# A fused transformer block kernel: four of eight experts split in the second product, front work moved to ScalarE, expert sums moved to VectorE

## The chip, the cores and the metric

One core of one Trainium2 chip. The time is device microseconds of one launch, as the median of repeated runs. Engines in profile rows: PE is TensorE's matmul, PEld its weight load, DVE is VectorE, ACT is ScalarE, POOL is GpSimd, SP is SyncE, which issues DMAs.

## What is computed

4096 tokens of 128 channels (fp32) go through six steps with residuals: the 8-expert block, segment attention, the 8-expert block again, the 32-expert block, linear attention, the 32-expert block again.

```python
# 8-expert block, on a layernormed x, 2 of 8 experts a token; all 8 are computed
xn = layernorm(x) * ln_gamma + ln_beta
abel_out = gelu(xn @ abel_w + abel_b)
topw, topi = top_k(xn @ moe_gate_w + moe_gate_b, 2); topw = softmax(topw)
w_dense = sum(one_hot(topi, 8) * topw[..., None], axis=-2)
h = gelu(einsum('bsd,edh->ebsh', xn, ew1) + eb1)        # 128 -> 256
eo = einsum('ebsh,ehd->ebsd', h, ew2) + eb2             # 256 -> 128
moe_out = einsum('ebsd,bse->bsd', eo, w_dense)
for i in range(3): moe_out = moe_out @ expm(gens[i])
gate = sigmoid(concatenate([abel_out, moe_out]) @ gc_w + gc_b)
return x + abel_out * (1 - gate) + moe_out * gate
...
# 32-expert block: one expert a token
e = argmax(x @ router_w.T + router_b)
y = relu(relu(x @ w1[e] + b1[e]) @ w2[e] + b2[e])       # 128 -> 32 -> 128
```

## The kernel before

Everything stays in SBUF between the stages. A `setup` block loads and splits the weights and makes the product of the three matrix exponentials (`rotation`) by a Taylor sum and 18 squarings, TensorE and VectorE taking turns. Then six stage blocks run, each with one hand-written instruction order per engine; semaphores order the engines among each other, and the engines meet at the end of a block. A stage walks over 8 chunks of 512 tokens (4 tiles of 128).

**Split products.** A matrix product in full fp32 is done in one of two ways: one fp32 matmul (two instructions in a trace), or three fp32r matmuls, high x high, high x low, low x high, where the high part is the value rounded to fp32r and the low part the rest. In `ffn0_stage` (8 experts) the first product is split (L824: `xt_hi`, `xt_lo`, `ew1_hi`, `ew1_lo`), the second is fp32 (L834, `out_product`, on `hid` and `ew2`).

**A chunk of `ffn0_stage`.** TensorE runs, for expert e = 0 to 7, `hidden(e)` (two units of three matmuls), then `out_product(e - 2)` (LAG0 = 2; for e = 0 and 1 it is that of the chunk before). ScalarE does the Gelu of both units (`gelus`, L902), VectorE multiplies the output of expert e - 2 by its weights (`weigh`, L950) into `weighted`, and GpSimd adds that to `moe` (`add`, L1085). The weights per token come as rows through DRAM (`w_rows`), broadcast to `wide` by DMA.

**Slots.** Between the experts stand the small steps, by the table AT0: slot 2e comes behind `hidden(e)` (on VectorE ahead of `weigh(e - 2)`), slot 2e + 1 behind `out_product` or `weigh`. For the next chunk ("front work"): `moments`; on GpSimd `power_step` (variance to the power -1/2, L491, and the keep scale and shift, L497 to L502); `normed` (writes `xs`, L512); on TensorE `turn` (transposes `xs`, L525); `keep` (`xt`, L533) and `split` (`xt_hi`, `xt_lo`, L549 and L551); `logits` together with the `abel` product (L649); `route_pair` (route_first, L660 to L675, and `abel_bias`, L966); `route_weights` (route_second, L685 to L692, makes `one_a`); on TensorE `w_turn` (L620); on ScalarE `w_kept`. For the chunk before: `rot` (L856), `dots_abel` and `dots_moe` (L989, L994, L999), `difference` (L1004), `gate` on ScalarE, `mix` (L1011, L1015). For the chunk itself `keep_input` (`kept`, L974).

**`ffn1_stage` (32 experts).** Eight units of four experts. The routed expert is picked by a product: `chosen` (one-hot rows, L747) is transposed (L720) and kept as `chosen_t` (L727); `blocked_t`, made of it by VectorE (L755, `route_last`), times `block_expert` puts a very negative value on the hidden units of other experts and adds the bias; `chosen_t` times `b2_split` adds the second bias.

## Time and profile before

| | us |
|---|---|
| median of 3 runs | 961.16 |
| lowest, highest | 960.86, 961.82 |
| profiled execution | 956.26 |
| its span, first to last instruction | 954.5 |
| TensorE busy | 859.2 (90%) |
| VectorE busy | 674.7 (71%) |
| ScalarE busy | 367.2 (38%) |
| GpSimd busy | 280.9 (29%) |

Stages in the span: setup to 61 us, 8-expert stage to 297, attention to 380, 8-expert stage to 619, 32-expert stage to 748, attention to 822, 32-expert stage to the end. The mean granted TensorE clock is 0.976 of full speed. The profiled execution is shorter than the median; sums are made against it. Busy shares are averages over stages with different limits, so the stage is what to read. TensorE's matmuls overlap at their ends: 512 columns in fp32r show 0.4 us, but the next starts 0.23 later, so starts are to be subtracted, not lengths added.

### The profile page before, as it was taken

The page shows a single profiled execution, that of the slowest core. Times are in us where ns is not written, and L with a number is a line of the kernel's source. Part 1 is how long each engine was busy: PE and PEld are TensorE (multiplying, and loading weights), DVE is VectorE, ACT ScalarE, POOL GpSimd, SP SyncE. Part 2 cuts the span into 40 slices and gives each one's busy share as a digit, 9 for nine tenths or more (in the row PEclk, how much of TensorE's full clock was granted, in tenths as well). Part 3 has the DMA queues.
Part 4 walks back from the last instruction along what each step waited for, and adds up shares of the span by engine and source line. Part 5 has one row for each costly group of instructions (what it writes and reads, how often), then busy time and mean ns, then how long its engine had stood idle before and what let it go on. Part 6 is the DMA issues. An engine that isn't in the chain of part 4 may idle for free. (4 is left out here: it accounts for less than half of the span.)

```text
span 954.5 us, 14576 instructions
## 1 busy us (share of the span) xinstructions
PE 859.2 (90%) x3803; PEld 601.7 (63%) x3803; DVE 674.7 (71%) x2291; ACT 367.2 (38%) x611; POOL 280.9 (29%) x343
## 2 busy tenths in 40 slices
PE   3889999999996886999999999799999777799998
PEld 3776656556564665665565666477777437677776
DVE  4966767767667796477676777677777694768784
ACT  1224443444442452434444434233333357133333
POOL 3514344444333242244443443210101344110000
PEclk9999999999997898999999999999999998999999
DMA  7022022222120000222210222000000000000001
GB/s 255 25 90 87 27 67 89 89 89 64 34 80 3 1 0 1 89 89 89 90 63 29 85 89 90 0 1 1 0 0 0 0 1 1 1 12 11 22 11 34
DMA packets 25613, 43.15 MB, mean 45 GB/s; under 512 B 2721, under 2 KB 7265, under 8 KB 25314
## 3 DMA queue, kind: packets, MB, share of 16 engines
q1 hardware_dynamic: 25570, 42.64, 13.9%
q8 instruction: 19, 0.31, 0.1%
q14 instruction: 24, 0.20, 0.1%
HBM read 40.20 MB, written 2.36 MB: 45 GB/s over the span
## 5 line engine op out<-in xcount | busy, mean ns | idle before, releaser
L902 ACT ACTIVATE room<-bank,cols 128x512 f32<-128x512 f32 x256 | 171.7, 687 | 202.8 <-PE bank L824 201.8
L834 PE MATMUL bank<-room,ew 128*128 128x512 f32 x512 | 240.2, 593 | 0.0
L1085 POOL TENSOR_TENSOR room<-room 128x512 f32<-128x512 f32 x108 | 138.2, 1279 | 264.7 <-DVE room L950 264.7
L824 PE MATMUL bank<-xt_hi,ew_hi 128*128 128x512 f32 x256 | 146.4, 572 | 1.7 <-PEq L1314 1.1
L834 PEld LDWEIGHTS bank<-room,ew 128*128 128x128 f32 x512 | 93.6, 190 | 70.6 <-issue 63.1
L950 DVE SCALAR_TENSOR_TENSOR room<-bank,cols,room 128x512 f32<-128x512 f32 x128 | 95.4, 746 | 47.1 <-PE bank L834 45.1
L1229 DVE SCALAR_TENSOR_TENSOR hid_lo<-bank,hid_hi 128x512 fp32r<-128x512 f32 x128 | 86.7, 687 | 52.9 <-ACT hid_hi L1201 52.0
L1201 ACT ACTIVATE hid_hi<-bank 128x512 fp32r<-128x512 f32 x128 | 76.3, 596 | 115.7 <-PE bank L1144 114.4
L824 PE MATMUL bank<-xt_hi,ew_lo 128*128 128x512 f32 x256 | 102.4, 400 | 0.0
L824 PE MATMUL bank<-xt_lo,ew_hi 128*128 128x512 f32 x256 | 101.9, 398 | 0.0
L512 DVE TENSOR_SCALAR xs<-x,moments,r_std 128x128 f32 (+1 forms) x192 | 78.3, 468 | 30.5 <-POOL keep_shift L502 25.7
L484 POOL TENSOR_SCALAR powed<-moments 128x4 f32<-128x4 f32 x48 | 10.9, 227 | 286.3 <-DVE moments L472 284.3
L824 PEld LDWEIGHTS bank<-xt_hi,ew_hi 128*128 128x128 f32 x256 | 48.9, 191 | 34.3 <-issue 28.2
L824 PEld LDWEIGHTS bank<-xt_lo,ew_hi 128*128 128x128 f32 x256 | 49.2, 192 | 32.0 <-issue 25.8
L491 POOL TENSOR_TENSOR r_std<-powed,neg_half 128x4 f32<-128x4 f32 (+1 forms) x48 | 64.8, 1350 | 4.0
L1141 PE MATMUL bank<-blocked_t,block_expert 128*128 128x512 f32 x128 | 55.1, 431 | 5.4 <-PEq L794 3.8
L824 PEld LDWEIGHTS bank<-xt_hi,ew_lo 128*128 128x128 f32 x256 | 48.4, 189 | 11.2
L1154 PE MATMUL bank<-hid_hi,w_hi 128*128 128x512 f32 x128 | 53.3, 416 | 0.0
L1144 PE MATMUL bank<-xt_hi,w_lo 128*128 128x512 f32 x128 | 51.0, 398 | 0.0
L1154 PE MATMUL bank<-hid_lo,w_hi 128*128 128x512 f32 x128 | 50.8, 397 | 0.0
L1144 PE MATMUL bank<-xt_hi,w_hi 128*128 128x512 f32 x128 | 50.8, 397 | 0.0
L1144 PE MATMUL bank<-xt_lo,w_hi 128*128 128x512 f32 x128 | 50.8, 397 | 0.0
(220 smaller groups left out, 1363.5 us busy)
## 6 DMA issues: line engine op xcount, KB each, us to landing
room<-w_rows_dram SPq DMA_DIRECT2D x128, 256.0 KB, 4.5
out<-x SPq DMA_DIRECT2D x8, 256.0 KB, 2.3
room<-in_ew SPq DMA_DIRECT2D x1, 1024.0 KB
ew<-in_ew SPq DMA_DIRECT2D x1, 1024.0 KB, 4.8
room<-in_w SPq DMA_DIRECT2D x2, 512.0 KB
mats<-in_mats SPq DMA_DIRECT2D x1, 596.0 KB, 5.3
rows<-in_rows SPq DMA_DIRECT2D x1, 340.5 KB, 4.0
w_rows_dram<-w_rows SPq DMA_DIRECT2D x16, 16.0 KB
```

The source lines that it names most:

```text
L491: nc.gpsimd.tensor_tensor(chip.r_std[:, p, 0:k, :], chip.powed[:, 0:k, :], chip.neg_half[:, 0:k * TPC].rearrange("p (a t) -> p a t", a=k), ...
L512: nc.vector.tensor_scalar(chip.xs[:, t, :].unsqueeze(1), chip.x[:, bass.ds(TPC * c + t, 1), :], chip.moments[:, p, t, 0:1], chip.r_std[:, ...
L824: last = nc.tensor.matmul(chip.bank[H[u % 4]][:], w[:, u, :], v[:, p, :], start=k == 0, stop=k == 2)
L834: last = nc.tensor.matmul(chip.bank[OUT[e % 2]][:], chip.ew2[:, u, :], hid[:, u % 8, :], start=j == 0, stop=j == HC - 1)
L902: nc.scalar.activation(hid[:, u % 8, :], chip.bank[H[u % 4]][:], ACT.Gelu, bias=chip.cols[:, COL["eb1"]][:, u:u + 1]).then_inc(gelu_done, 1)
L950: nc.vector.scalar_tensor_tensor(out=weighted[:, e % 2, :] if e else moe[:, p, :], in0=chip.bank[OUT[e % 2]][:], scalar=chip.cols[:, COL[" ...
L1085: nc.gpsimd.tensor_tensor(moe[:, p, :], moe[:, p, :], weighted[:, e % 2, :], ALU.add).then_inc(moe_added, 1)
L1141: nc.tensor.matmul(b[:], chip.block_expert[:, u, :], chip.blocked_t[:, p, :], start=True, stop=False)
L1144: last = nc.tensor.matmul(b[:], w[:, u, :], v[:, p, :], start=False, stop=k == 2)
L1154: last = nc.tensor.matmul(b[:], w[:, u, :], v[:, u, :], start=u == 0 and k == 0, stop=False)
L1201: nc.scalar.activation(chip.hid_hi[:, u, :], chip.bank[H[u % 4]][:], ACT.Relu).then_inc(hi_done, 1)
L1229: nc.vector.scalar_tensor_tensor(out=chip.hid_lo[:, u, :], in0=chip.bank[H[u % 4]][:], scalar=0.0, in1=chip.hid_hi[:, u, :].bitcast(F32), ...
```

## The change

1. **Split in the second product.** For experts 1, 3, 5 and 7 (SPLIT) `out_product` uses three fp32r matmuls for each of its two units. ScalarE rounds the Gelu's output to `hid_hi` (`high_parts`, behind slot 2e), VectorE makes `hid_lo` (`low`, behind weigh and sum). `ew2` of these experts is split in setup.
2. **Front work on ScalarE.** In all but the last chunk of a call ScalarE writes `xs` (an Identity with scale and bias from two columns that GpSimd makes in two further small steps), `xt` and `xt_hi`; VectorE keeps `xt_lo` (slot 7). `kept` is written by ScalarE in every chunk. The slots `rot`, `dots_moe` and `difference` go from 7 to 8, `mix` from 9 to 10, `route_pair` from 9 to 10.
3. **Sums on VectorE.** `add` moves from GpSimd to VectorE, one expert behind its `weigh`; `weighted` has four buffers. GpSimd keeps `power_step` alone.
4. **One selection tile.** `chosen` has 128 columns: 32 with "is another expert", 64 with the one-hot twice, two of ones. Its transpose serves both products; `blocked_t` and `route_last` go.

```diff
 E0, HC = 8, 2
+SPLIT = (1, 3, 5, 7)
...
 AT0 = dict(
-    rot=7, first_abel_mm=2, turn=6, logits=10, w_turn=14,
-    first_abel=5, abel=11, gate=10, pair=12, w_kept=15,
-    first_bias=4, dots_abel=2, dots_moe=7, difference=7, mix=9, keep_input=15, moments=1, normed=3, keep=4, split=6,
-    route_pair=9, route_weights=12,
-    power=0)
+    rot=8, first_abel_mm=2, turn=6, logits=10, w_turn=14,
+    first_abel=5, normed=4, keep=7, gate=9, pair=12, abel=13, w_kept=15, keep_input=15,
+    moments=0, dots_abel=2, first_bias=4, dots_moe=8, difference=8, low=7, mix=10, route_pair=10, route_weights=12)
...
+    def normed_by_scalar(self, act, c, p):
+        if known(c) != 0:
+            act.wait_ge(self.turned, n)
+        wait_alone(act, self.r_step, self.r_steps * n + 5, chip.sem("act_passed"))
+        for t in range(TPC):
+            nc.scalar.activation(chip.xs[:, t, :].unsqueeze(1), chip.x[:, bass.ds(TPC * c + t, 1), :], ACT.Identity,
+                                 bias=chip.norm_shift[:, p, t:t + 1], scale=chip.r_std[:, p, 1, t:t + 1]).then_inc(
+                                     self.xs_ready, 1)
...
             def out_product(c, e):
                 n = E0 * (base + c) + e
-                pe.wait_ge(gelu_done, HC * n + HC)
                 wait(pe, weighted_done, n - 1)
-                for j in range(HC):
-                    u = HC * e + j
-                    last = nc.tensor.matmul(chip.bank[OUT[e % 2]][:], chip.ew2[:, u, :], hid[:, u % 8, :],
-                                            start=j == 0, stop=j == HC - 1)
+                if e in SPLIT:
+                    i = HC * SPLIT.index(e)
+                    pe.wait_ge(lo_done, SPLITS * (base + c) + i + HC)
+                    k = 0
+                    for j in range(HC):
+                        for w, v in ((chip.ew2_hi, chip.hid_hi), (chip.ew2_hi, chip.hid_lo),
+                                     (chip.ew2_lo, chip.hid_hi)):
+                            last = nc.tensor.matmul(chip.bank[OUT[e % 2]][:], w[:, i + j, :], v[:, i + j, :],
+                                                    start=k == 0, stop=k == 5)
+                            k += 1
...
+            def high_parts(c, e):
+                wait(act, out_done, E0 * (base + c) + e - 7)
+                for j in range(HC):
+                    u = HC * e + j
+                    i = HC * SPLIT.index(e) + j
+                    act.wait_ge(gelu_done, U0 * (base + c) + u + 1)
+                    nc.scalar.activation(chip.hid_hi[:, i, :], hid[:, u % 8, :], ACT.Copy).then_inc(hi_done, 1)
...
+            def add(c, p, e):
+                if e == 0:
+                    return
+                dve.wait_ge(weighted_done, E0 * (base + c) + e + 1)
+                wait(dve, moe_added, (E0 - 1) * (base + c) + e - 1)
+                nc.vector.tensor_tensor(moe[:, p, :], moe[:, p, :], weighted[:, e % WEIGHTED, :], ALU.add).then_inc(
+                    moe_added, 1)
...
+            def low(c, e):
+                for j in range(HC):
+                    i = HC * SPLIT.index(e) + j
+                    dve.wait_ge(hi_done, SPLITS * (base + c) + i + 1)
+                    nc.vector.tensor_tensor(chip.hid_lo[:, i, :], hid[:, (HC * e + j) % 8, :],
+                                            chip.hid_hi[:, i, :].bitcast(F32), ALU.subtract).then_inc(lo_done, 1)
...
                     between(2 * e, c, p)
                     if e >= LAG:
                         weigh(c, p, e - LAG)
+                        if e > LAG:
+                            add(c, p, e - LAG - 1)
+                        elif known(c) != 0:
+                            add(c - 1, 1 - p, E0 - 1)
                     elif known(c) != 0:
                         weigh(c - 1, 1 - p, e - LAG + E0)
+                        add(c - 1, 1 - p, e - LAG - 1 + E0)
+                    if e in SPLIT:
+                        low(c, e)
                     between(2 * e + 1, c, p)
```

The order of the instructions, at three places. TensorE in the loop of the 8-expert stage, around one expert's second product; before (`hid` and `ew2` are the operands of L834):

```order
L824 MATMUL bank<-xt_hi,ew_lo 128x512
L830 ISA
L834 MATMUL bank<-room,ew 128x512 x2
L182 REGISTER_ALU
L824 MATMUL bank<-xt_hi,ew_hi 128x512
```

and now:

```order
L860 MATMUL bank<-xt_hi,ew_lo 128x512
L869 REGISTER_ALU
L874 MATMUL bank<-hid_hi,ew_hi 128x512
L874 MATMUL bank<-hid_lo,ew_hi 128x512
L874 MATMUL bank<-hid_hi,ew_lo 128x512
L874 MATMUL bank<-hid_hi,ew_hi 128x512
L874 MATMUL bank<-hid_lo,ew_hi 128x512
L874 MATMUL bank<-hid_hi,ew_lo 128x512
L184 REGISTER_ALU
L860 MATMUL bank<-xt_hi,ew_hi 128x512
```

Two fp32 matmuls have become six fp32r ones, at the same place in the queue. VectorE in the same loop, from `abel_bias` (the two 128x256 rows) to the weights of the experts; before:

```order
L966 TENSOR_TENSOR room<-bank,rows 128x256 x2
L946 REGISTER_ALU
L182 REGISTER_ALU
L950 SCALAR_TENSOR_TENSOR room<-bank,cols,room 128x512
L685 TENSOR_SCALAR pair_w<-pair 128x4 x2
```

and now:

```order
L1047 TENSOR_TENSOR room<-bank,rows 128x256 x2
L184 REGISTER_ALU
L1022 SCALAR_TENSOR_TENSOR room<-bank,cols,room 128x512
L184 REGISTER_ALU
L1033 TENSOR_TENSOR room<-room 128x512
L1055 REGISTER_ALU
L1056 TENSOR_TENSOR hid_lo<-room,hid_hi 128x512
L1055 REGISTER_ALU
L1056 TENSOR_TENSOR hid_lo<-room,hid_hi 128x512
L722 TENSOR_SCALAR pair_w<-pair 128x4 x2
```

A sum (L1033) and two low parts (L1056) stand between `weigh` and the weights. GpSimd in setup, from the power step's end to the end of its block; before:

```order
L499 TENSOR_SCALAR keep_scale<-r_std 128x4
L502 TENSOR_SCALAR keep_shift<-mean_r 128x4
L329 TENSOR_TENSOR w_lo<-room,w_hi 128x1024 x2
L329 TENSOR_TENSOR b_split<-room,hid_hi 32x128
L329 TENSOR_TENSOR hid_hi<-room,block_expert 1x1024
```

and now:

```order
L512 TENSOR_SCALAR keep_scale<-r_std 128x4
L515 TENSOR_SCALAR keep_shift<-mean_r 128x4
L340 TENSOR_TENSOR ew_lo<-ew,ew_hi 128x1024
L335 TENSOR_TENSOR w_lo<-room,w_hi 128x1024 x2
L335 TENSOR_TENSOR b_split<-room,b_split 32x128
L335 TENSOR_TENSOR hid_hi<-room,block_expert 1x1024
```

The low part of `ew2`'s four experts (L340) has come in front of those of `w1` and `w2`.

## Rows read from the trace of the kernel before

**Rows 1.** stretches: start:end, length, busy PE, PEld, DVE, ACT, POOL; PEclk, DMA share, GB/s.

```profile
60.80:294.00 233.20, 223.99 (x828) 140.32 (x828) 159.00 (x564) 96.97 (x158) 92.08 (x98) 0.99 0.23 73
...
126.40:155.40 29.00, 28.03 (x106) 17.44 (x105) 20.56 (x75) 12.07 (x20) 12.08 (x13) 1.00 0.22 74
```

**Rows 2.** waits of TensorE from 90 to 260 us: total, times, longest.

```profile
PE bank L525 <- DVE xs L512: 3.0, 6, 0.6
PE bank L620 <- DVE one_a L692: 3.0, 6, 0.6
```

**Rows 3.** TensorE in order of time: start, length, instruction, [idle before it].

```profile
133.56 1.09 PE L649 MATMUL bank<-mats,xt 128*128 128x136 f32 x8
...
144.65 0.40 PE L824 MATMUL bank<-xt_hi,ew_lo 128*128 128x512 f32 x1
144.88 1.88 PE L834 MATMUL bank<-room,ew 128*128 128x512 f32 x4
...
148.00 1.88 PE L834 MATMUL bank<-room,ew 128*128 128x512 f32 x4
```

**Rows 4.** VectorE in order of time, one chunk.

```profile
126.63 0.81 DVE L533 TENSOR_SCALAR xt<-bank,cols 128x512 f32<-128x512 f32 x1 [0.75 <-PE bank L525]
...
128.47 0.69 DVE L551 TENSOR_TENSOR xt_lo<-xt,xt_hi 128x512 fp32r<-128x512 f32 x1
129.08 0.74 DVE L950 SCALAR_TENSOR_TENSOR room<-bank,cols,room 128x512 f32<-128x512 f32 x1
129.74 0.28 DVE L989 CUSTOM_DVE_ANT_0 room<-bank,rows 128x128 f32<-128x128 f32 x1
...
131.21 0.68 DVE L1004 TENSOR_TENSOR room<-bank,room 128x512 f32<-128x512 f32 x1
...
134.66 0.17 DVE L1011 TENSOR_SCALAR gate<-gate 128x4 f32<-128x4 f32 x1 [1.55 <-ACT gate L913]
...
138.37 0.74 DVE L950 SCALAR_TENSOR_TENSOR room<-bank,cols,room 128x512 f32<-128x512 f32 x1
140.48 0.24 DVE L685 TENSOR_SCALAR pair_w<-pair 128x4 f32<-128x4 f32 x2 [1.37 <-ACT pair L627]
...
141.33 0.75 DVE L950 SCALAR_TENSOR_TENSOR room<-bank,cols,room 128x512 f32<-128x512 f32 x1
...
144.81 2.10 DVE L974 TENSOR_SCALAR room<-x,keep_scale,keep_shift 128x128 f32 x4
...
152.80 2.08 DVE L512 TENSOR_SCALAR xs<-x,moments,r_std 128x128 f32 x4 [1.54 <-POOL keep_shift L502]
```

**Rows 5.** ScalarE's Gelu from SBUF, a group: xcount, busy us and mean ns.

```profile
L909 ACT ACTIVATE room<-room 128x512 f32<-128x512 f32 x16 | 10.1, 630 | 53.3 <-DVE room L966 53.2
```

**Rows 6.** ScalarE's one 128x128 pass from SBUF, in order of time.

```profile
364.18 0.31 ACT L1446 ACTIVATE room<-room 128x128 f32<-128x128 f32 x1 [4.34 <-DVE room L1513]
```

**Rows 7.** GpSimd beside VectorE, in order of time, at two places.

```profile
152.75 1.28 POOL L1085 TENSOR_TENSOR room<-room 128x512 f32<-128x512 f32 x1
...
265.49 1.16 POOL L491 TENSOR_TENSOR r_std<-powed,neg_half 128x4 f32<-128x4 f32 x1
...
265.71 0.68 DVE L994 SCALAR_TENSOR_TENSOR room<-room 128x512 f32<-128x512 f32 x1
```

**Rows 8.** GpSimd's power on 8 columns, a group.

```profile
L491 POOL TENSOR_TENSOR r_std<-powed,neg_half 128x8 f32<-128x8 f32 x16 | 32.1, 2005 | 1.3
```

**Rows 9.** the tail of the second call, in order of time.

```profile
606.03 5.32 PE L834 MATMUL bank<-room,ew 128*128 128x512 f32 x12
...
614.20 1.16 PE L856 MATMUL bank<-rotation,room 128*128 128x128 f32 x8 [2.86 <-DVE room L1069]
```

**Rows 10.** setup: GpSimd, VectorE and TensorE, each in order of time.

```profile
34.41 4.67 POOL L329 TENSOR_TENSOR w_lo<-room,w_hi 128x1024 fp32r<-128x1024 f32 x2
...
36.47 3.35 DVE L512 TENSOR_SCALAR xs<-x,moments,r_std 128x128 f32<-128x128 f32 x4
...
40.22 1.05 PE L427 MATMUL bank<-room 128*128 128x128 f32 x7 [2.79 <-DVE room L387]
```

More of the change, by code:

```diff
@@ L44 @@
 SCALE = HEAD ** -0.5
-ROOM = 3 * TOKENS + 4 * CH
+ROOM = 3 * TOKENS + 6 * CH
 BLOCKED = 2.0 ** 100
+OTHER, PICK_HI, PICK_LO = (slice(32 * k, 32 * k + 32) for k in range(3))
+B1_HI, B1_LO = 96, 97
 NROT = 3
@@ L75 @@
     y=0, one_kept=5,
-    add=5, moments=0, normed=1, keep=2, split=2, route=4, block=5)
+    add=5, moments=0, normed=1, keep=2, split=2, route=4)
 def layout(*fields):
@@ L903, in gelus, with keep_input @@
                                          bias=chip.cols[:, COL["eb1"]][:, u:u + 1]).then_inc(gelu_done, 1)
+            def high_parts(c, e):
+                wait(act, out_done, E0 * (base + c) + e - 7)
+                for j in range(HC):
+                    u = HC * e + j
+                    i = HC * SPLIT.index(e) + j
+                    act.wait_ge(gelu_done, U0 * (base + c) + u + 1)
+                    nc.scalar.activation(chip.hid_hi[:, i, :], hid[:, u % 8, :], ACT.Copy).then_inc(hi_done, 1)
+            def keep_input(c, p):
+                wait_alone(act, x_new, TPC * (base + c), chip.sem("act_passed"))
+                for t in range(TPC):
+                    nc.scalar.activation(kept[:, t, :].unsqueeze(1), x[:, bass.ds(TPC * c + t, 1), :], ACT.Identity,
+                                         bias=chip.keep_shift[:, p, t:t + 1],
+                                         scale=chip.keep_scale[:, p, t:t + 1]).then_inc(kept_done, 1)
             def abel_step(c, p):
@@ L923, in between @@
                 f, n, q = coming(front, ahead, c, p)
+                if slot == AT0["keep_input"] - (3 if known(c) == NCH - 1 else 0):
+                    keep_input(c, p)
+                if f is front:
+                    if slot == AT0["normed"]:
+                        f.normed_by_scalar(act, n, q)
+                    if slot == AT0["keep"]:
+                        f.keep_and_high_by_scalar(act, n, q)
                 if f:
@@ L1037, in between @@
                         f.moments_step(dve, n, q)
-                    if slot == AT0["normed"]:
+                    if slot == AT0["normed"] and f is not front:
                         f.normed_step(dve, n, q)
-                    if slot == AT0["keep"]:
+                    if slot == AT0["keep"] and f is not front:
                         f.keep_step(dve, n, q)
-                    if slot == AT0["split"]:
-                        f.split_step(dve, n, q)
+                    if slot == AT0["low"]:
+                        if f is front:
+                            f.low_step(dve, n, q)
+                        else:
+                            f.split_step(dve, n, q)
                     if slot == AT0["route_pair"]:
@@ L1137, in hidden @@
                     front.wait_xt(pe, c)
-                    pe.wait_ge(front.blocked_made, base + c + 1)
+                    pe.wait_ge(front.rows_kept, base + c + 1)
                 wait(pe, lo_done, U1 * (base + c) + u - 3)
                 b = chip.bank[H[u % 4]]
-                nc.tensor.matmul(b[:], chip.block_expert[:, u, :], chip.blocked_t[:, p, :], start=True, stop=False)
+                nc.tensor.matmul(b[:], chip.block_expert[:, u, :], chip.chosen_t[:, p, :], start=True, stop=False)
                 for k, (w, v) in enumerate(((chip.w1_hi, chip.xt_hi), (chip.w1_hi, chip.xt_lo),
@@ L1596, in _ @@
             ahead.route_second(dve, 0, 0)
-            ahead.route_last(dve, 0, 0)
         @block.gpsimd
@@ L1827, in _ @@
             ahead.route_second(dve, 0, 0)
-            ahead.route_last(dve, 0, 0)
         @block.gpsimd
```

181 lines of the change are left out of this document (94 added, 87 removed).

## The prediction, made before the run

> **What bounds the kernel now.** I read the windows first. The first 8-expert stage takes 233 us of the 954.5, with TensorE busy for 224 (96%); the second is its repeat. A steady chunk in it lasts 29.0 us: TensorE 28.0 busy, VectorE 20.6, ScalarE 12.1, GpSimd 12.1 [rows 1]. So a microsecond counts only if it leaves TensorE's queue or is a wait of TensorE. Its waits come next: from 90 to 260 us there are two kinds, six of each, 0.5 us each. The turn of the next chunk's normalized tile waits for `xs`, and the turn of the expert weights waits for `one_a` [rows 2]. The rest of the chunk is matmuls back to back.
>
> **The split products (edit 1).** In the time order of TensorE the last fp32r matmul of a product and what follows start 0.23 apart (144.65, 144.88), and one expert costs 148.00 - 144.88 = 3.12 us [rows 3]: six fp32r matmuls of the first product, 6 x 0.234 = 1.40, and the two fp32 ones of the second, which leaves 1.72 for these (the row says x4, two instructions for each). Six fp32r matmuls instead cost 1.40, 0.32 less. There are 4 experts x 8 chunks x 2 calls = 64; the last two of each call lie in the tail, counted on its own. 60 x 0.32 = **-19.2 us**. I see no other end for this term: shapes and weight loads are those of the first product, which keeps this pace already.
>
> **The front work on ScalarE, the sums on VectorE (edits 2 and 3).** First the load. VectorE loses the four `xs` (2.08 us), the four `kept` (2.10) and `xt` (0.81) with its cast: over 5.0. It gains 7 sums and 8 low parts, all 512 wide with two inputs; the nearest row is `xt_lo`, 128.47, with the next instruction at 129.08: 0.61 each, 9.2 in all [rows 4]. 20.6 - 5.0 + 9.2 = 24.8, of a chunk that should last 27.4. ScalarE gains 8 high parts (Copies from SBUF, 128x512; the Gelu of that shape has 0.63 [rows 5]), `xt` and `xt_hi` at the same price, and eight 128x128 passes, 0.31 by the one row of that size [rows 6], up to 0.5 since theirs take scale and bias from pointers: 12.1 + 6.3 + 2.5 = 21, at most 22.4. Both fit under TensorE.
>
> *The wait for `xs`.* VectorE's four `xs` take 2.08 us: GpSimd's sum of 1.28 us starts 0.05 before them, and the first stands until it has ended [rows 4, 7]. In the new kernel that sum is gone, and so are these four. ScalarE starts `xs` behind the Gelus of expert 2 and needs about 1.3 us; TensorE turns behind expert 3's first product, 1.72 + 1.40 = 3.1 us behind expert 2's. I let the wait go: 12 x 0.5 = **-6.1 us**; 0 if ScalarE is late.
>
> *The wait for `one_a`.* Here VectorE's queue grows. From the rotation of the chunk before (slot 8 now) to the turn of the weights TensorE has out 2 1.72, first product 1.40, logits 1.0 [rows 3], out 3 1.40, first product 1.40, out 4 1.72, first product 1.40: 10.0 us. VectorE starts 0.3 later, when that rotation has landed: dots 1.47 and difference 0.61, weigh 0.66, sum 0.61, mix, route and abel 3.71 (134.66 to 138.37), weigh 0.66, sum 0.61, two low parts 1.22, weights 0.85 (140.48 to 141.33): 10.4 [rows 4], with sum and low parts at 0.61. Some of the 1.47 is GpSimd's sum standing in the way, which goes. So `one_a` comes 0.3 to 0.7 behind TensorE; 0.5 is lost today. I take 0.6, 12 x 0.1 = **+1.2 us**. Ends: 12 x -0.2 = -2.4, and 12 x 1.2 = +14 if this queue runs a tenth (1.0 us) slower than its rows.
>
> *The low parts.* Out e needs low e. TensorE has 1.40 + 1.40 + 1.72 + 1.40 = 5.9 us between the end of expert e's first product and out e. Gelu 0.7, high parts 1.2 and then VectorE's two 1.2 make 3.1; weigh and sum of the experts before, ahead of them in VectorE's queue, 1.3. It holds unless VectorE is 1.5 us behind; taken as 0.
>
> *The tail of a call.* Behind the last turn of weights (606.03) TensorE has three outs, and the rotation waits for the sums until 614.20 [rows 9]. Now: out 5 until 607.4; weigh 5, sum 4 and two low parts until 610.1, which lets out 7 end at 611.5; the dots of `abel` 1.5, weigh 6, sum 5, weigh 7, sums 6 and 7 end at 614.7. **+0.5 us** a call, +1.0; ends 0 and +3.
>
> *Setup.* GpSimd makes three 1024-wide low parts in a row where it made two, each 4.67 / 2 = 2.34 us. VectorE's `xs` meet them: one slips in between two, the next stands until the second has ended, the four take 3.35, and TensorE idles 2.79 behind them, in the chain of squarings that nothing covers [rows 10]. One more in the row holds the third `xs` as the second is held: **+2.4 us**; ends 0 (the `xs` slip in early) and +4.7.
>
> *What costs nothing.* `blocked_t` goes and the comparison becomes two: inside a 32-expert stage TensorE has work in front of both; at its start each is a fraction of a microsecond, one way and the other. Wider selection and bias tiles leave 512 columns in each matmul. Two small GpSimd steps more stand before `keep_shift`, which has the whole chunk. The new setup loads and splits lie beside the squarings. The Identity adds no table load: ScalarE's order has four before and after.
>
> **Sum.** -19.2 - 6.1 + 1.2 + 1.0 + 2.4 = -20.7. The profiled execution took 956.26 (its span 954.5), 4.9 under the median of 961.16; the difference is taken to hold for the median: 961.2 - 20.7 = **940.5 us**.
>
> **A rule against the change.** GpSimd's power, 2.0 us on 8 columns [rows 8], stays beside VectorE, and each chunk has 15 more VectorE instructions with two SBUF inputs to meet it. The row of such a one, L994, starts at 265.71 inside a power that runs from 265.49 to 266.65, and takes 0.68 as elsewhere [rows 7]: the power did not hold it. The Trainium skill, "SBUF — State Buffer", section "SBUF: two separate sides", says that a VectorE instruction with two SBUF inputs and a GpSimd instruction that reads SBUF exclude each other for the whole instruction. By that rule the power would hold one in each chunk, 14 x 2.0 = 28 us and 968 for the kernel if no idle of VectorE took it up; by the row it holds none and the sum stays. Here the row decides.
>
> **Rivals.**
> 1. *VectorE comes late.* Order, not load: the chain to `one_a` slips by 1 us a chunk, and low 5 with it. For it: 24.8 of 27.4 us busy leaves little to catch up. Against: the waits of today, 1.55 for `gate` and 1.37 for `pair` [rows 4], are for TensorE's or ScalarE's pace and shrink in a fuller queue. 12 to 14 us lost: 953.
> 2. *VectorE becomes the bound, and the kernel slower than before.* Place: the steady chunk. 24.8 of work, the waits for `gate` and `pair` left whole (2.9), and a power of 2.0 in front of a sum make 29.7: 14 x 0.7 = +9.8, with setup and tail +3.4: 974. It decides from a chunk of 28.8 on. Against: the row of L994, and the order, in which those waits shrink. The rule that it needs is the skill's, above.
> 3. *More goes than I let go.* The wait for `one_a` vanishes (12 x 0.6 = 7.2 less than my sum): 933, and 931 if setup hides its part.
>
> **Numbers.** Forecast 0.63 (936 to 946), rival 1 0.22 (946 to 957), rival 2 0.06, rival 3 0.09. The range leaves out rival 2, half of rival 3 and the upper end of rival 1: 934 to 954. What a measurement of this kernel can tell from no change is 0.2%, 1.9 us. Faster 0.92, the same 0.03, slower 0.05.
>
> **What would show it.** After: a steady chunk of about 27.4 us; six fp32r matmuls in 1.40 us where L834 stood; no wait for `xs` in the 8-expert stages, and one of about 0.6 for `one_a`; VectorE near 25 and ScalarE near 21 us busy in a chunk; setup 2.4 longer; the 32-expert stages as before. A wait of TensorE for `hid_lo`, or one for `one_a` over 1.5, is rival 1. A chunk over 28.8 with VectorE never idle is rival 2. A sum on VectorE far over 0.7 us under the power would prove the rule.

## The result, and the profile after it

The changed kernel takes 935.87 us (median of 4 runs, 934.62 to 937.14), the kernel before beside it 961.01 (960.74 to 961.82): a ratio of 0.9737, with a 95% interval from 0.9719 to 0.9755. The forecast was 940.5, the range 934 to 954. The profiled execution took 934.62 us, its span 932.9. Against the profiled one of before, 956.26, that is 21.6 less, and this is the number that the stages below add up to; the medians are 25.1 apart, because the profiled execution of before lay 4.75 under the median of 961.01 and this one 1.25 under its own.

The start of the first matmul of each stage divides the span:

| stage | before, us | after, us | difference | forecast |
|---|---|---|---|---|
| setup | 61.1 | 65.1 | +3.9 | +2.4 |
| 8 experts, first call | 236.6 | 223.2 | -13.4 | -11.5 |
| first attention stage | 82.1 | 82.0 | 0 | 0 |
| 8 experts, second call | 239.4 | 226.3 | -13.1 | -11.5 |
| 32 experts, first call | 131.2 | 131.1 | 0 | 0 |
| second attention stage | 71.9 | 72.0 | +0.2 | 0 |
| 32 experts, second call | 132.3 | 133.2 | +0.8 | 0 |

First the windows, as in [rows 1]: a stretch of the first 8-expert stage, and a steady chunk (start:end, length, busy time of TensorE, its weight loads, VectorE, ScalarE, GpSimd; granted clock, DMA share, GB/s).

```profile
65.10:288.20 223.10, 213.47 (x892) 152.04 (x892) 187.24 (x622) 161.19 (x297) 31.66 (x58) 0.99 0.24 76
140.50:167.40 26.90, 26.53 (x112) 18.97 (x112) 23.51 (x82) 20.47 (x39) 4.23 (x8) 1.00 0.24 79
```

The chunk is 26.9 us, every second or third one 27.13; 27.0 on average, where 29.0 stood and 27.4 was forecast. VectorE has 23.5 us busy in it (24.8 forecast), ScalarE 20.5 (21), GpSimd 4.2. TensorE is as full as before, with less to do. Its waits from 90 to 260 us are one row, where [rows 2] has two:

```profile
PE bank L657 <- DVE one_a L729: 2.2, 6, 0.4
```

The one for `xs` has left the list, the one for `one_a` is still there. In TensorE's order of time, the split products and what stands between them:

```profile
140.59 0.60 PE L657 MATMUL bank<-ident,one_a 128*8 128x128 f32 x4 [0.37 <-DVE one_a L729]
...
146.95 0.39 PE L874 MATMUL bank<-hid_hi,ew_hi 128*128 128x512 f32 x1
...
148.35 0.39 PE L860 MATMUL bank<-xt_hi,ew_hi 128*128 128x512 f32 x1
...
149.75 1.88 PE L881 MATMUL bank<-room,ew 128*128 128x512 f32 x4
...
152.87 0.60 PE L549 MATMUL bank<-ident,xs 128*128 128x128 f32 x4
```

From 146.95 to 148.35 a split product takes 1.40 us. From 149.75 to 152.87, 3.12 us, is the fp32 product and a first product, the same as in [rows 3].

A little of the wait for `xs` is left, in the chunks of 27.13 us. GpSimd, VectorE, ScalarE and TensorE in such a chunk, in order of time:

```profile
119.91 0.95 POOL L496 TENSOR_SCALAR powed<-moments 128x4 f32<-128x4 f32 x1
119.92 0.69 DVE L1033 TENSOR_TENSOR room<-room 128x512 f32<-128x512 f32 x1
...
124.20 1.65 ACT L536 ACTIVATE xs<-x,norm_shift,r_std 128x128 f32 x4 [0.69 <-POOL norm_shift L508]
...
125.50 0.40 PE L860 MATMUL bank<-xt_hi,ew_lo 128*128 128x512 f32 x1
125.90 0.66 PE L549 MATMUL bank<-ident,xs 128*128 128x128 f32 x4
```

A GpSimd step on 4 columns takes 0.95 us where it takes 0.19 in the chunk behind it: VectorE's sum and dots run beside it. Three more of these small steps are stretched in this chunk, to between 0.52 and 0.67, beside sums and low parts. ScalarE's `xs` then waits 0.69 us for `norm_shift`, and TensorE's turn starts 0.40 behind the last matmul, where 0.23 is the pace. In the next chunk, of 26.91 us, only two steps behind `norm_shift` are stretched, and the turn starts 0.23 behind.

VectorE's queue up to the weights, in order of time:

```profile
164.19 0.74 DVE L1022 SCALAR_TENSOR_TENSOR room<-bank,cols,room 128x512 f32<-128x512 f32 x1
164.85 0.68 DVE L1033 TENSOR_TENSOR room<-room 128x512 f32<-128x512 f32 x1
165.45 1.29 DVE L1056 TENSOR_TENSOR hid_lo<-room,hid_hi 128x512 fp32r<-128x512 f32 x2
166.65 0.23 DVE L722 TENSOR_SCALAR pair_w<-pair 128x4 f32<-128x4 f32 x2
...
167.25 0.19 DVE L729 TENSOR_TENSOR one_a<-one_a,one_b 128x32 f32<-128x32 f32 x1
```

The weighing of expert 3, a sum, the two low parts of expert 5 and then the weights, none with an idle time before it. The waits for `gate` and `pair` of [rows 4] are gone from it: a fuller queue took them up.

The tail of the first call, TensorE in order of time:

```profile
278.15 0.47 PE L874 MATMUL bank<-hid_hi,ew_hi 128*128 128x512 f32 x1 [1.02 <-DVE hid_lo L1056]
...
282.82 2.07 PE L903 MATMUL bank<-rotation,room 128*128 128x128 f32 x8 [3.04 <-DVE room L1033]
```

The setup, GpSimd, VectorE and TensorE in order of time:

```profile
34.69 2.36 POOL L340 TENSOR_TENSOR ew_lo<-ew,ew_hi 128x1024 fp32r<-128x1024 f32 x1
37.01 4.65 POOL L335 TENSOR_TENSOR w_lo<-room,w_hi 128x1024 fp32r<-128x1024 f32 x2
...
36.41 5.59 DVE L525 TENSOR_SCALAR xs<-x,moments,r_std 128x128 f32<-128x128 f32 x4
...
42.40 2.93 PE L436 MATMUL bank<-room 128*128 128x128 f32 x12 [5.02 <-DVE room L398]
```

and its windows behind that:

```profile
38.00:42.00 4.00, 0.00 (x0) 0.00 (x0) 4.00 (x4) 0.00 (x0) 3.86 (x3) 0.72 0.00 0
42.00:46.00 4.00, 3.60 (x17) 3.61 (x18) 2.34 (x6) 0.00 (x0) 2.65 (x2) 0.50 0.00 0
```

In the setup the `xs` take 5.59 us where [rows 10] has 3.35, and TensorE does nothing for 5.02 us where it had 2.79; behind that its granted clock is 0.50, the lower of its two levels (1.2 GHz), and the matmuls of the squarings, which nothing covers, are slow on top of being late. The clock was 1.00 there before.

### The profile page after: what moved, and what is told of

The parts are those of the page before. It is cut to its first block and busy times, and to the rows that moved or that the text cites. A ratio compares the mean times of both kernels' runs of the same rounds, so it can differ in the third digit from the quotient of the medians.

```text
span 932.9 us, 15245 instructions
## 1 busy us (share of the span) xinstructions
PE 839.1 (90%) x3931; PEld 628.8 (67%) x3931; DVE 724.7 (78%) x2379; ACT 493.6 (53%) x885; POOL 162.9 (17%) x269
## 5 line engine op out<-in xcount | busy, mean ns | idle before, releaser
L860 PE MATMUL bank<-xt_hi,ew_hi 128*128 128x512 f32 x256 | 127.0, 496 | 1.7 <-PEq L1383 1.1
L881 PE MATMUL bank<-room,ew 128*128 128x512 f32 x256 | 120.3, 592 | 0.0
L1056 DVE TENSOR_TENSOR hid_lo<-room,hid_hi 128x512 fp32r<-128x512 f32 x128 | 82.2, 683 | 8.0 <-ACT hid_hi L958 8.0
L1033 DVE TENSOR_TENSOR room<-room 128x512 f32<-128x512 f32 x112 | 76.3, 681 | 0.2
L958 ACT ACTIVATE hid_hi<-room 128x512 fp32r<-128x512 f32 x128 | 73.1, 622 | 0.0
L881 PEld LDWEIGHTS bank<-room,ew 128*128 128x128 f32 x256 | 47.4, 189 | 35.1 <-issue 30.7
L500 POOL TENSOR_TENSOR r_std<-powed,neg_half 128x4 f32<-128x4 f32 (+1 forms) x48 | 62.0, 1292 | 4.1 <-POOL powed L493 0.2
L1212 PE MATMUL bank<-chosen_t,block_expert 128*128 128x512 f32 x128 | 54.2, 423 | 4.7 <-PEq L830 3.5
L874 PE MATMUL bank<-hid_hi,ew_hi 128*128 128x512 f32 x128 | 54.7, 427 | 2.1 <-DVE hid_lo L1056 2.0
L525 DVE TENSOR_SCALAR xs<-x,moments,r_std 128x128 f32 (+1 forms) x136 | 50.8, 435 | 6.4 <-POOL r_std L500 4.6
```

The costliest lines, as they stand in the source:

```text
L860: last = nc.tensor.matmul(chip.bank[H[u % 4]][:], w[:, u, :], v[:, p, :], start=k == 0, stop=k == 2)
L881: last = nc.tensor.matmul(chip.bank[OUT[e % 2]][:], chip.ew2[:, u, :], hid[:, u % 8, :], start=j == 0, stop=j == HC - 1)
L958: nc.scalar.activation(chip.hid_hi[:, i, :], hid[:, u % 8, :], ACT.Copy).then_inc(hi_done, 1)
L1033: nc.vector.tensor_tensor(moe[:, p, :], moe[:, p, :], weighted[:, e % WEIGHTED, :], ALU.add).then_inc(moe_added, 1)
L1056: nc.vector.tensor_tensor(chip.hid_lo[:, i, :], hid[:, (HC * e + j) % 8, :], chip.hid_hi[:, i, :].bitcast(F32), ALU.subtract).then_inc(lo_ ...
L1212: nc.tensor.matmul(b[:], chip.block_expert[:, u, :], chip.chosen_t[:, p, :], start=True, stop=False)
```

## The experiments

All are edits of the changed kernel. Each ratio is against the kernel before, run on the same chip in the same turn. Differences from the changed kernel, which was run at another time, are of the medians in us; taken from the ratios instead they come out up to 3 us different. The stages and chunks are those of one profiled execution of each kernel.

### No split product

```
-SPLIT = (1, 3, 5, 7)
+SPLIT = ()
```
and without the high and low parts of `ew2` in the setup.

> The changed kernel with no expert split in the second product (all eight fp32 again) and without the load and split of its weights in the setup; the front work stays on ScalarE, the sums on VectorE. Theory A (the split products are the gain, size by size as in the prediction): the steady chunk goes from 26.9 back to about 28.1 (4 x 0.32 more), the setup from 65.05 to about 61.1, so 935.9 + 64 x 0.32 - 3.9 = about 952.5 us; 6 us of the 25 then belong to the front work and the sums. Theory B (the freed VectorE is the gain and the splits bring little): the chunk stays under 27.4 and the kernel comes at or under 940. If the splits bring more than their product's time, over 957.

Measured: 945.05 us, ratio 0.9849 (0.9833 to 0.9866). Neither number: the splits are worth 9.2 us net (10.8 by the ratios), and what is left of the change 15. In the traces the two calls are 9.4 us longer than in the changed kernel, the setup 1.4 shorter, and the two attention stages, whose code is the same, 3.5 longer. The window of a chunk:

```profile
141.00:168.63 27.63, 27.63 (x106) 17.59 (x105) 18.97 (x73) 16.76 (x31) 3.48 (x8) 1.00 0.25 77
```

The turn of `xs` behind a first product, TensorE in order of time:

```profile
153.66 0.40 PE L852 MATMUL bank<-xt_hi,ew_lo 128*128 128x512 f32 x1
153.90 0.60 PE L541 MATMUL bank<-ident,xs 128*128 128x128 f32 x4
```

and the same turn in the trace of before:

```profile
154.01 0.40 PE L824 MATMUL bank<-xt_hi,ew_lo 128*128 128x512 f32 x1
154.94 0.66 PE L525 MATMUL bank<-ident,xs 128*128 128x128 f32 x4 [0.53 <-DVE xs L512]
```

TensorE is never idle in the chunk, and none of its waits is left. So front work and sums are worth 29.03 - 27.63 = 1.40 us a chunk, and not the 1.0 that two waits of 0.5 give. The reason is how the idle time is counted. It begins where the profile models the end of the last matmul, 0.40 behind its start, while a matmul that waits for nothing starts 0.24 behind the last (153.66 to 153.90). In the trace of before these two starts are 0.93 apart, so that wait cost 0.69, where the row says 0.53. Over the six of each from 90 to 260 us the mean is 0.67 for `xs` and 0.66 for `one_a`, and the turn of a late `xs` takes 0.05 longer (0.49 for 0.44): 1.38 together.

It also gives TensorE's own work with four splits: 27.63 - 4 x 0.32 = 26.35 us. The changed kernel's 27.0 is that, a wait for `one_a` of 0.53 in each chunk (starts 0.76 apart for 0.23), and 0.22 more in each of the longer ones, the late `xs`. **A split is worth 0.32 us as forecast, and half of what the four bring is given back by these waits.** In the setup, the first stage starts at 63.6 here, 1.4 earlier. That is little more than the noise: six kernels with the setup of the changed one, all with TensorE idle for 5.0 us in it, start their first stage at 64.0 to 65.3. What is sure is that the setup stays over 2 us longer than before, with a stall of 3.11 us (2.79 before) and a granted clock of 0.64 in the 4 us from 40 on; at 2.79 it had stayed at 1.00.

### The sums back on GpSimd

```
-    nc.vector.tensor_tensor(moe[:, p, :], moe[:, p, :], weighted[...], ALU.add)
+    nc.gpsimd.tensor_tensor(moe[:, p, :], moe[:, p, :], weighted[...], ALU.add)
```
in its old place in GpSimd's order.

> The changed kernel with the seven sums of a chunk back on GpSimd in its old order; everything else as changed. VectorE has 7 x 0.68 = 4.8 us less to do in a chunk (23.5 to 18.7). Theory A (GpSimd's 512-wide sum holds a VectorE instruction that starts under it, as in the rows of before): low parts, dots or weighings that start under a sum grow from 0.68 to as much as 1.3 us, `one_a` comes later than the 0.38 us of now and the tail too: about the same to 6 us slower, 936 to 942, and where a low part is held TensorE waits for `hid_lo`. Theory B (VectorE's load is what costs in the changed kernel and the sums there are no help): the wait for `one_a` goes and the kernel is faster by up to 12 x 0.38 + some of the tail's 2 x 3 = 5 to 8 us, 928 to 931.

Measured: 989.43 us, 1.0321 (1.0291 to 1.0351). By far the largest effect of all, 54 us over the changed kernel, nine times the upper end of theory A. Its profiled execution, at 984.02, is the shortest of its four. The window of a chunk:

```profile
148.08:178.69 30.61, 26.97 (x112) 18.80 (x113) 24.61 (x74) 20.52 (x39) 13.34 (x15) 1.00 0.20 69
```

VectorE in order of time:

```profile
155.67 1.38 DVE L1070 CUSTOM_DVE_ANT_0 room<-room,rows 128x128 f32<-128x128 f32 x1
...
175.56 2.37 DVE L1056 TENSOR_TENSOR hid_lo<-room,hid_hi 128x512 fp32r<-128x512 f32 x2
```

and GpSimd beside it:

```profile
155.51 1.40 POOL L1163 TENSOR_TENSOR room<-room 128x512 f32<-128x512 f32 x1 [2.81 <-DVE room L1022]
...
175.80 1.58 POOL L1163 TENSOR_TENSOR room<-room 128x512 f32<-128x512 f32 x1 [4.20 <-DVE room L1022]
```

A dot that takes 0.29 takes 1.38 when the sum started first; two low parts take 2.37 for 1.28; the sum itself 1.58 for 1.28. VectorE has seven instructions of 0.68 fewer and is still busier, 24.6 us instead of 23.5: about 5.9 us a chunk are standing. VectorE also waits for a sum, 1.6 us a chunk, before it can weigh the next expert. And GpSimd's power now stands behind a sum: ScalarE's `xs` waits for it, TensorE's turn for them (9.2 us in six chunks), and the turn of the weights for `one_a` (9.8 in five). The Trainium skill, "SBUF — State Buffer", section "SBUF: two separate sides", states the exclusion of a VectorE instruction with two SBUF inputs and a GpSimd instruction that reads SBUF, for the whole instruction; for GpSimd's 512-wide sum this trace agrees (the dot of 1.38 us ends 0.14 behind the sum), and its power held none in any trace here. Theory A was right in its mechanism and far too low in its price, since it counted one hold on one queue and not what stands behind it on four.

### The front work back on VectorE

`xs`, `xt` and `xt_hi` of the 8-expert stages go back; `kept` stays on ScalarE.

> The changed kernel with `xs`, `xt` and `xt_hi` of the 8-expert stages back on VectorE in every chunk (`kept` stays on ScalarE); VectorE gets 4 x 0.35 + 0.75 + 0.4 = 2.6 us more in a chunk, 23.5 to 26.1 of a chunk of 26.9. Theory A (order and load of VectorE decide from here, the first two rivals of the prediction): the wait for `one_a` grows to over 1 us and TensorE waits for `hid_lo` or `xs`; chunk 27.5 to 28.5, so 8 to 22 us slower, 944 to 958. Theory B (VectorE has room in either case and the front work on ScalarE is worth only the 0.5 us wait for `xs`, which is gone with the GpSimd sum anyway): within 2 us of 935.9.

Measured: 956.36 us, 0.996 (0.9939 to 0.998), theory A. The window of a chunk:

```profile
171.73:200.45 28.72, 27.03 (x112) 18.83 (x113) 25.71 (x87) 17.96 (x33) 5.04 (x8) 1.00 0.22 74
```

TensorE's waits from 90 to 260 us:

```profile
PE bank L657 <- DVE one_a L729: 6.4, 6, 1.1
PE bank L686 <- DVE room L1080: 2.2, 6, 0.4
PE bank L549 <- DVE xs L525: 0.8, 3, 0.3
```

2.2 us more on VectorE made the chunk 1.5 longer (28.5 in the mean). The two calls are 18.7 us longer than in the changed kernel; 3.8 more lie in the first attention stage, whose code is the same (taken up below, with the clock). VectorE is idle for 3.0 of 28.7 us, and still TensorE waits for it in three places. So this was the first rival's ground, and four splits need the front work gone: with it on VectorE all the splits and sums leave 3.7 us of gain over the kernel before (7.8 in the two calls, by the trace).

### Which order, and how many splits

Two kernels on the wait for `one_a`. In the first the weights go ahead of the low parts of expert 5:

```
-                    if e in SPLIT:
+                    if e in SPLIT and e != 5:
                         low(c, e)
                     between(2 * e + 1, c, p)
+                    if e == 5:
+                        low(c, e)
```
with `route_weights=11`. In the second only three experts are split, `SPLIT = (1, 3, 7)`; the setup still splits the weights of four.

> The changed kernel with one swap in VectorE's queue: the four instructions that make the expert weights (`one_a`) stand ahead of the two low parts of expert 5 instead of behind them. The first four runs say that TensorE's own work in a chunk is 27.63 - 4 x 0.32 = 26.35 and that the rest of the 27.0 (mean of 26.90 and 27.13) is the wait for `one_a`. Theory A (that wait is the order of the queue, not its load): `one_a` comes 1.2 us earlier, the wait goes, the chunk is 26.35, and 7 chunks x 2 calls x 0.65 = 9 us go: about 927 us. Low 5 is made at the same time plus 0.7, over 2 us before its product. Theory B (VectorE's load, 23.5 of 26.9 us, is what holds TensorE): another wait takes its place, for `hid_lo` or the rotation's sums, and less than 3 us are gained.

> The changed kernel with three experts split (1, 3 and 7); expert 5 has its two fp32 products again, and its high and low parts are not made. Theory A (an expert's split is worth 0.32 us of TensorE, and its low parts cost the wait for `one_a` behind them): TensorE's work is 26.67 a chunk, the wait is gone, so the chunk is 0.33 shorter than the 27.0 of four splits: 14 x 0.33 = 4.6 us faster, about 931. Theory B (the wait has nothing to do with low part 5): the chunk is 0.32 longer, 27.3, and the kernel about 940.

Measured: 932.47 us, 0.9694 (0.9673 to 0.9716), and 935.1, 0.9736 (0.972 to 0.9753). A chunk with the swap, and one with three splits:

```profile
166.54:193.33 26.79, 26.79 (x113) 18.96 (x112) 23.43 (x81) 20.34 (x39) 5.04 (x8) 1.00 0.24 79
```
```profile
138.92:165.62 26.70, 26.70 (x112) 18.69 (x111) 22.39 (x80) 19.43 (x37) 4.23 (x8) 1.00 0.23 79
```

With three splits every chunk is 26.69 us, as theory A has it (27.63 - 3 x 0.32 = 26.67), and no wait: **three splits are as fast in the loop as four in a better order, and 0.3 us a chunk faster than four as they stand.** With four and the swap the first full chunk of each call is 26.36, TensorE's own work, and the others are 26.6 or 26.8: half of the 0.6 is still lost. No idle time is listed, but the starts of two instructions show where 0.2 of it is:

```profile
166.54 0.60 PE L657 MATMUL bank<-ident,one_a 128*8 128x128 f32 x4
167.08 0.50 PE L874 MATMUL bank<-hid_hi,ew_hi 128*128 128x512 f32 x1
```

The product of expert 5 comes right behind the turn of the weights, 0.54 behind its start where it was 0.35. VectorE's row of low 5 starts at 165.74 and takes 1.28, until 167.02: the two, low part and weights, are wanted at the same moment, and the swap only chose which is late. The expectation had put that product 2 us later than it is. The chunks of 26.8 are those with the late `xs`, 0.2 us as in the changed kernel.

That the kernel with three splits is no faster than the changed one, although its chunks are, was not expected. Its chunks win 3.8 us in the two calls, but the calls are only 1.9 us shorter: behind the last turn of weights of a call the two products of expert 5 cost 0.32 us more each, where there is no wait to win. And its first attention stage takes 85.5 us instead of 82.0, and that of the one with the swap 85.8, with not a line of theirs changed. That belongs to the next group. The swap's profiled execution, 937.74, is also the slowest of its four; the fastest takes 929.80.

### The setup, and the clock at the end of a stage

The first kernel makes the low parts of `ew2` and `w1` before the power and the one of `w2` after VectorE's `xs`; the second holds this last one until `xt_lo` is made too; in the third the setup is as changed, and 22 matmuls that nobody reads fill TensorE's idle time at the end of the first attention stage.

```
-                    pool.wait_ge(const_made, consts)
-                    front.power_step(pool, 0, 0)
                     pool.wait_ge(ew2_high, 1)
                     nc.gpsimd.tensor_tensor(chip.ew2_lo...)
+                if n == 1:
+                    pool.wait_ge(const_made, consts)
+                    front.power_step(pool, 0, 0)
+                    pool.wait_ge(front.xs_ready, TPC)     # second kernel: xt_ready, 3
```
```
+            def fill(n):
+                for _ in range(n):
+                    nc.tensor.matmul(chip.bank[QB][:], chip.w1_hi[:, 0, :], chip.w1_hi[:, 0:4, :], ...)
```

> The changed kernel with another order of GpSimd's setup work alone: the low parts of `ew2` and of the second weights come before the power, and the last 1024-wide low part waits until VectorE's four `xs` have been made. Theory A (the setup's 3.9 us more than before are GpSimd's low parts holding `xs`, 5.59 us for what takes 1.1 undisturbed, and the lower clock that TensorE is granted behind the stall): `xs` takes 1.1 to 1.5 us, the granted clock of the squarings stays at 1.00, and the first 8-expert stage starts at 59 to 60 us instead of 65.05: 5 to 6 us faster, about 930. Theory B (the setup is set by something else that is late next, loads or low parts that the first chunk needs): it starts at 62 or later, at most 3 us gained.

> As the kernel with the other order of GpSimd's setup, but the last 1024-wide low part waits until VectorE has made `xt`, `xt_hi` and `xt_lo` too: in that kernel `xs` took 1.11 instead of 5.59 us, but the low part then stood in the way of the cast (2.42 instead of 0.43) and the granted clock fell to 0.50 all the same, so that the first stage began at 63.9. Theory A (each stall of VectorE behind GpSimd counts until none is left): cast 0.43, no clock under 1.00 in the squarings, the stage begins at 60.5 or before. What the whole gains is uncertain by the attention stage, which has been 82.0 or 85.5 us long with the same code: 931 if it is 82.0, 935 if it is 85.5. Theory B (something else of the setup is late next): it begins at 63 or later.

> The changed kernel with 22 fp32r matmuls that nobody reads (128x512, each 0.23 us at clock 1.00) put in front of five waits of TensorE at the end of the first attention stage, where it sits idle 1.0 to 2.0 us each time. They compute nothing that is used. Theory A (the attention stage ends and the next 8-expert stage begins at granted clock 0.50 because TensorE had been idle half the time before, and when exactly it falls decides whether the stage takes 82.0 or 85.5 us): the clock stays at 1.00 from 355 to 380 us, where it is 0.50 to 0.72 for 8 us now, and 2 to 4 us are gained: 932 to 934. Theory B (the idle is in a chain of VectorE's and ScalarE's that the fillers only delay): the same or up to 2 us slower.

Measured: 936.24 us, 0.9752 (0.9736 to 0.9768); 927.0, 0.9657 (0.9633 to 0.9682); 932.34, 0.9708 (0.9675 to 0.9741).

The first kernel gained nothing. VectorE in its setup, in order of time:

```profile
36.23 1.11 DVE L527 TENSOR_SCALAR xs<-x,moments,r_std 128x128 f32<-128x128 f32 x4
...
40.74 2.42 DVE L591 CAST xt_hi<-xt 128x512 fp32r<-128x512 f32 x1
```

and a window behind the stall:

```profile
46.00:50.00 4.00, 4.00 (x21) 4.00 (x21) 1.09 (x3) 0.00 (x0) 0.00 (x0) 0.50 0.02 4
```

The `xs` are back at 1.11 us, but the low part of `w2` now holds the cast (2.42 for 0.43), TensorE stalls for 3.16 us behind it, the clock falls all the same, and the stage starts at 63.9. In the second kernel nothing holds VectorE, the clock of the squarings stays at 1.00 and the stage starts at 58.3, 6.8 us earlier than in the changed kernel and 2.8 earlier than before the change. So the whole growth of the setup was GpSimd's low parts standing in VectorE's way, one after the other, and the clock behind them. Of the 8.9 us that this kernel is faster than the changed one, 6.8 are in the setup.

But the first kernel ought still to have been 1.1 us faster, and it was not: its attention stage took 85.5 us. The windows at the end of that stage, of the first kernel, of the changed one, and of the third, with the fillers:

```profile
360.00:365.00 5.00, 5.00 (x23) 4.79 (x23) 1.65 (x17) 0.78 (x2) 0.00 (x0) 0.50 0.00 0
```
```profile
365.00:370.00 5.00, 2.17 (x12) 1.32 (x12) 1.34 (x7) 0.59 (x1) 0.48 (x1) 0.74 0.00 0
370.00:375.00 5.00, 4.73 (x13) 3.75 (x14) 1.30 (x8) 1.85 (x3) 2.86 (x8) 0.57 0.46 131
```
```profile
365.00:370.00 5.00, 4.08 (x23) 2.70 (x21) 1.36 (x7) 0.59 (x1) 0.51 (x1) 1.00 0.00 0
370.00:375.00 5.00, 4.82 (x25) 4.12 (x26) 1.80 (x9) 3.71 (x7) 2.87 (x8) 1.00 0.42 143
```

TensorE is half idle over the last 15 us of the stage, a chain of short steps through three engines. In the kernels shown here without fillers the granted clock falls to 0.50 there, in the changed one some 3 us before the end of the stage, in the first kernel of this group some 13 us before it. The profiled executions without fillers have stages of 81.6 to 82.1 us (four kernels) and of 85.5 to 85.8 (four, all with the fall 12 to 13 us before the end); that the early fall makes the stage longer is read from this comparison, and no run tried it alone. It is not the whole story: the kernel without splits has its fall 3 us before the end and a stage of 84.0. With the fillers the clock does not fall there. The stage is 81.9 long, as in the changed kernel, and the next one passes from its first turn of the weights to its second in 23.5 us instead of 25.4. Of these 1.9 us, 0.8 are lost again at the end of that call, where the clock falls earlier than in the changed kernel (at 589.4 us against 592.7). The medians say 3.5 us, but their intervals (0.9675 to 0.9741 and 0.9719 to 0.9755) overlap. The Trainium skill, "TensorE: Matmul & The Clock Gate", section "Part 1: The HAM clock gate (the "warmup" mystery)", says that the same kernel runs another number of its matmuls at the low clock from run to run. The runs here agree as far as they go: of the four executions of the kernel with the swap the one of 929.80 us has a mean granted clock of 0.975, the one of 937.74 a mean of 0.964.

### The three together, and fillers everywhere

> The changed kernel with three of the edits tried one by one together: GpSimd's setup work behind VectorE's (alone 8.9 us faster than the changed kernel), the expert weights ahead of low part 5 (3.4), and the 22 fp32r matmuls that nobody reads at the end of the first attention stage (3.5). If the three are apart from each other: 935.9 - 8.9 - 3.4 - 3.5 = about 920 us, with a chunk of 26.6 to 26.8, the first stage from 58.3 us, and no low clock around the end of the attention stage. If the gain of the first was partly luck with the moment at which the clock falls, as the attention stage of 81.6 in it suggests, the fillers add less to it: 922 to 925.

> As the kernel with the three edits together, with 45 more matmuls that nobody reads per pass through: 8 and 12 around the last rotation of each 8-expert stage, 14 in the 5.4 us idle of the second attention stage, and 3, 4 and 4 at its end. The granted clock is 0.50 to 0.60 for 4 to 8 us behind each of these places in all kernels so far, where TensorE then has work that it is waited for. Theory A (the idle before it makes the clock fall, and the work after it pays): each of the four places gives back 1 to 2.5 us, so 4 to 8 us faster than the kernel with the three edits, 912 to 917. Theory B (the stages after them wait for VectorE and ScalarE anyway, or the clock falls all the same): within 2 us of it.

Measured: 920.53 us, 0.959 (0.9574 to 0.9605), where 920 was expected; and 917.75, 0.9556 (0.9539 to 0.9573). Both beat the kernel before and the changed one, the second by 18 us. The fillers at the other places brought 2.8 us, less than the 4 to 8 expected, with intervals that just do not overlap. The stretch around the end of the first call, and what comes behind it, with fillers:

```profile
276.00:280.00 4.00, 3.42 (x13) 2.01 (x13) 3.48 (x19) 0.54 (x2) 0.67 (x2) 1.00 0.01 2
280.00:284.00 4.00, 2.58 (x18) 2.01 (x16) 1.32 (x6) 1.73 (x3) 1.87 (x4) 1.00 0.12 15
284.00:288.00 4.00, 2.37 (x7) 1.36 (x8) 3.74 (x19) 1.18 (x3) 1.55 (x4) 0.67 0.00 0
```
and without them:
```profile
276.00:280.00 4.00, 0.75 (x1) 0.50 (x2) 3.61 (x19) 0.30 (x1) 0.67 (x2) 0.50 0.00 0
280.00:284.00 4.00, 4.00 (x10) 2.19 (x9) 1.20 (x9) 1.37 (x2) 1.34 (x3) 0.50 0.13 16
```

They kept the clock up to 285 us, and it fell then, in the attention stage, which has idle time of its own: the call is 0.8 us shorter, but the stage behind it is 84.5 us long instead of 82.4. Here they cost more than they brought. At the other places with fillers (the end of the second call, the idle of the second attention stage, its end) it stayed up, and those stages are 0.8 to 1.5 us shorter each.

## Why the prediction was right, step by step

**What bounds the kernel** held: TensorE's queue and its waits. A chunk lost what left the queue and what went of the waits, and nothing else.

**The split products**, -0.32 each: right. The six matmuls take 1.40 us, and each split changes TensorE's own chunk by 0.31 to 0.32 (27.63, 26.69 and 26.36 us for none, three and four).

**The wait for `xs`** went nearly as forecast, but the term was mis-sized: 0.5 was the row's idle time, and the wait cost 0.72 with its slower turn. Of that 0.22 came back in 5 of the 12 chunks. This makes -7.5 us where -6.1 was forecast. What comes back hangs on a term that was put at nothing, the "two small GpSimd steps more": `norm_shift` is one of them, and VectorE's new sums and low parts hold these steps. Neither engine's part of the move would have done it alone: by the starts, the wait is 1.7 us with the sums on GpSimd, and 0.2 to 0.4 in every second chunk with the front work on VectorE.

**The wait for `one_a`**: the forecast was 0.5 before and 0.6 after, +1.2 in all. It was 0.66 before and is 0.53 after, so -1.6. The walk through VectorE's queue, which goes by starts, was right to 0.1 us; what it was set against, 0.5 before, was the idle time of a row. Together the two terms are 4.2 us better than forecast, and the two calls 3.4 (26.5 against 23.1); the tails took 0.6 of the difference.

**The tail**: +0.5 a call was forecast. From the last turn of the weights in a call to the start of the next stage it was 40.3 us before (257.40 to 297.72) and is 39.8 (248.42 to 288.25); six splits stand in this stretch, the last two of them inside the tail's own sum; the other four should have taken 1.3 out of it, so the tail grew by 0.8. The wait of 1.02 us for `hid_lo` ahead of the last product is the one that the walk has at its low parts; it costs nothing itself, since the sums behind it (a wait of 3.04, 2.86 in [rows 9]) are later still. The prediction calls 606.03 the place behind the last turn of weights; it is where the last three second products start, and that turn stands a chunk earlier, at 577.98.

**The setup**: +2.4 forecast, +3.9 measured. The row grew as forecast (5.59 - 3.35 = 2.24), and TensorE's stall with it (5.02 - 2.79 = 2.23). The step that was missing is the clock: behind that stall it fell, and the other 1.7 us come with it (0.7 to 2.0 in six kernels with this stall). With the low part of `ew2` gone the clock falls too, at a stall of 3.11 us, and the setup is still 2.5 longer than before. The two small GpSimd steps push the row of low parts from 34.41 to 34.69, and whether that changes which `xs` is caught was not tried apart.

**The low parts**, 0: right but for the tail; no wait for `hid_lo` in the loop.

**The rule against the change** rested on one row of before. The trace of after has every low part of the two calls within 673 to 693 ns and every sum within 670 to 693:

```profile
L1056 DVE TENSOR_TENSOR hid_lo<-room,hid_hi x128: 673/684/693, 69.4 to 586.3; 128x512 fp32r<-128x512 f32 x128
```
```profile
L1033 DVE TENSOR_TENSOR room<-room x112: 670/682/693, 79.2 to 591.1; 128x512 f32<-128x512 f32 x112
```

None was held by the power, though it runs beside VectorE's queue in each chunk and seven of the sums start inside one, and so do 39 dots on two SBUF inputs, of 0.28 to 0.29 us each. What holds VectorE is GpSimd's wide sums, which the change takes away: here the rule cuts for the change and not against it. It also works the other way round: VectorE's sums and low parts hold GpSimd's small steps, which is what brings a part of the wait for `xs` back. Rival 2, which needed the rule, had its mechanism in the kernel with the sums on GpSimd, 30.6 us a chunk.

**The sum** came out 20.7 against 21.6 in the profiled executions, from errors of both signs: +1.5 in the setup, +0.8 in the last stage (its first 6 us at a granted clock of 0.50 to 0.77, 1.00 before), -3.4 in the two calls. That they cancel down to 0.9 is luck. The medians are 4.6 us under the forecast of 940.5, and most of that is in no term: the prediction let the difference of two profiled executions hold for the medians, but the one of before lies 4.75 us under its median and the one of the changed kernel 1.25. The measured time lies at the fast end of the range. Rival 3, that more goes than was let go, was the nearest in size, but not in mechanism: the wait for `one_a` did not vanish.

**Rival 1** did not come, but was near: with 2.2 us more on VectorE a chunk costs 1.5 us more.

## What to carry to other kernels

Take the price of a wait from the starts of two instructions, one that waited and one that did not, and not from the idle time in its row: on TensorE the two were 0.16 to 0.17 us apart here, on a wait of 0.5. Work taken off GpSimd can be worth more than its own time if its instructions are wide and read SBUF, because they hold VectorE's; and when it is moved behind something, look at each instruction of both engines that then stands beside one of the other, not at the first. When each further step of an optimization uses a second engine, look for the wait that it creates there: in the loop the fourth split expert brought nothing that the third had not.

## What was not expected of the hardware

- Seven GpSimd 128x512 sums a chunk beside VectorE cost 3.6 us a chunk of 27 (30.6 against 27.0), although GpSimd was busy for 13.3 of 30.6 us only.
- GpSimd's power on 4 or 8 columns never held a VectorE instruction with two SBUF inputs; its low parts and sums on 512 or more columns did, for about 1.1 us in the chunks, and also the tensor_scalar and the cast in the setup, which have one SBUF input (the cast 2.42 for 0.43).
- VectorE's 128x512 sums and low parts stretched GpSimd's steps on 4 columns from 0.19 to as much as 0.95 us, and through ScalarE that reached TensorE.
- TensorE's granted clock fell to 0.50 behind a stall of 3.11 us in one kernel and stayed at 1.00 behind one of 2.79 in another. Where it falls in a half idle stage differs from kernel to kernel, and the same code took 81.6 to 85.8 us. A change of 1 to 3 us can disappear in that; fillers took it away at one place and moved it on at another.
- How much of the 3.5 us that the fillers brought lies at that place on an average execution is open, since one profile of each kernel was taken.
